# An operand stage with one measured norm, expert slots split 128+64 rows, and loads placed in the stage ahead

**Profile.** How to read it: one execution, slowest core, us unless ns; L and a number is a source line. 1 busy time by engine, 2 the same in 40 slices (tenths; PEclk the granted TensorE clock), 3 DMA queues, 4 the chain that set the end, 5 groups by cost and what they waited for, 6 DMA issues and landing times. The chain is left out here.

```text
span 2493.3 us, 49652 instructions
## 1 busy us (share of the span) xinstructions
PE 1826.6 (73%) x19296; PEld 1439.9 (58%) x19297; DVE 1328.3 (53%) x2824; ACT 843.0 (34%) x1633; POOL 409.2 (16%) x406
## 2 busy tenths in 40 slices
PE   6999945656498846699995159992886739964695
PEld 6999921312377633244444159992564739963695
DVE  4565449698255557787763213333578475534232
ACT  5555525253000000177773023331443214411121
POOL 0000015335000010100000422222000335502221
PEclk9999968878699966599997579996887555575898
DMA  2000020000000011312205211113111140016112
GB/s 112 18 26 18 1 67 0 0 1 0 12 1 0 0 31 47 74 34 47 49 17 162 111 44 41 41 41 91 29 20 16 32 96 0 1 36 194 44 41 86
DMA packets 103224, 104.79 MB, mean 42 GB/s; under 512 B 41748, under 2 KB 93009, under 8 KB 102483
## 3 DMA queue, kind: packets, MB, share of 16 engines
q1 hardware_dynamic: 95828, 84.40, 13.3%
q0 software_dynamic: 6720, 13.80, 1.6%
q10 hardware_dynamic: 576, 5.31, 0.5%
HBM read 76.31 MB, written 34.67 MB: 45 GB/s over the span
## 5 line engine op out<-in xcount | busy, mean ns | idle before, releaser
L306 PE MATMUL img_out<-img_w,img_feat 128*128 128x192 f32 x1728 | 287.3, 330 | 27.5 <-ACT img_feat L286 24.2
L306 PEld LDWEIGHTS img_out<-img_w,img_feat 128*128 128x128 f32 x1728 | 286.7, 193 | 27.4 <-ACT img_feat L286 23.9
L1140 DVE TENSOR_REDUCE att_peak<-att_bank 128x1 f32<-128x512 f32 x240 | 153.1, 684 | 42.4 <-PE att_bank L1250 42.0
L1194 ACT ACTIVATE att_probs<-att_bank 128x512 f32<-128x512 f32 x240 | 131.9, 610 | 70.6 <-PE att_bank L1262 70.4
L241 DVE SCALAR_TENSOR_TENSOR img_rest<-img_x,img_back,img_whole 128x1024 f32<-128x1024 f32 x60 | 77.1, 1284 | 125.0 <-ACT img_whole L273 124.9
L1721 PE MATMUL moe_slots_bank<-moe_slots_xT,moe_slots_wide 96*128 96x128 f32 x1152 | 139.2, 278 | 2.0 <-ACT moe_slots_xT L1689 2.0
L1721 PEld LDWEIGHTS moe_slots_bank<-moe_slots_xT,moe_slots_wide 96*128 96x128 f32 x1152 | 137.3, 195 | 2.7 <-issue 2.7
L420 POOL TENSOR_TENSOR txt_read<-txt_state,txt_c_row 128x1536 f32<-128x1536 f32 x32 | 110.0, 3437 | 174.7 <-DVE txt_state L501 174.7
L1250 PE MATMUL att_bank<-att_k,att_q 96*128 96x512 bf16 x480 | 123.5, 323 | 14.1 <-DMA att_k<-qk_rows 12.3
L604 PE MATMUL txt_bank<-txt_read,all_ident 128*128 128x512 f32 x192 | 103.5, 681 | 32.4 <-POOL txt_read L420 32.4
L1262 PE MATMUL att_bank<-att_q,att_k 99*128 99x512 bf16 x480 | 113.8, 303 | 1.9 <-ACT att_probs L1194 1.0
(11 more groups left out here) (424 smaller groups left out, 3899.5 us busy)
## 6 DMA issues: line engine op xcount, KB each, us to landing
moe_w<-in_moe_w SPq DMA_DIRECT2D x16, 576.0 KB
ffn_w<-in_ffn_w SPq DMA_DIRECT2D x16, 576.0 KB
qk_rows<-qk_parts SPq DMA_DIRECT2D x8, 720.0 KB, 6.0
att_q<-qk_rows SPq DMA_DIRECT2D x72, 80.0 KB, 2.8
att_k<-qk_rows SPq DMA_DIRECT2D x72, 80.0 KB, 3.3
img_x<-in_x SPq DMA_DIRECT2D x20, 256.0 KB, 2.9
moe_x_rows<-in_moe_blank SPq DMA_DIRECT2D x1, 4632.0 KB, 17.4
moe_slots_x<-moe_x_rows SPq DMA_DIRECT2D x48, 96.5 KB, 1.9
```

The costliest lines, as they stand in the source:

```text
L306: ins = nc.tensor.matmul(out[:, t, 0:C], feat[:, g % RING, part, t * P:(t + 1) * P], w[:, k, :], start=(k == 0), stop=(k == KTILES - 1))
L1140: ring.take(nc.vector.tensor_reduce(peak[:, j, s, 0:1], bank[:, slot, :], AX.X, ALU.max))
L1194: ring.take(nc.scalar.activation(probs[:, m % KEEP, j, 0:UNIT], bank[:, slot, :], ACT.Exp, scale=float(D) ** -0.5))
```

**Starting point.**

| what | value |
|---|---|
| median of 3 runs | 2484.48 us (2482.19 to 2487.05) |
| profiled execution, its time / its span | 2495.26 us / 2493.3 us |
| TensorE busy | 1826.6 us (73%) |
| VectorE busy | 1328.3 us (53%) |
| ScalarE busy | 843.0 us (34%) |
| GpSimd busy | 409.2 us (16%) |

**Reference program.**

```python
h = concatenate([tok(x), txt(x_txt)])
h = h + performer(layernorm(h))
# layer 0: x = layernorm(h)
x = x + attention(layernorm(x, ln1_g, ln1_b), Wqkv, Wproj)
x = x + moe(layernorm(x, ln2_g, ln2_b))          # top 2 of 8 experts
h = h + x
h = h + delta_mix(layernorm(h))
# layer 1: xt = layernorm(h); gate picks one of 8 experts
h = h + (gelu(xt @ w1[e] + b1[e]) @ w2[e] + b2[e])
# in both expert layers w1[e] is 192 x 768 and w2[e] is 768 x 192
```

**Modification.**

1. Picture and text: the loads of the picture stage change their order and queue; the text's word lookup, its weights and its selection matrix are loaded in the picture stage, where also the embedding rows are gathered. A small sine runs ahead of the first features.
2. Performer: its three weights are loaded in the text stage.
3. `load` sends a tensor whose number of rows is no multiple of 16 as two transfers.
4. Operand stage: the mean and variance of a row are measured once, and the scale of the second norm is calculated from the first variance. ScalarE makes the first two parts of the split and the values, VectorE the remainder and the third part. The next batch's norm stands between the pieces. The parts have two buffers, and the first batch's stacked operands are loaded here.
5. Expert slots: a slot's 192 channels are 128 rows and 64 rows. The 64-row weights of three blocks lie on partitions 0 to 63, those of the other three on 64 to 127. The six blocks have a bank each. In the second expert stage the bias goes into the GELU.
6. The mixing stage's three masks and the vectors of the first routing are among the stage's loads, with no block of their own. Routing waits for its loads later.

```diff
@@ image_embedding, sync engine
-                sp.dma_start(freq[:, :], io["freq"]).then_inc(fixed_in, 16)
-                sp.dma_start(shift[:, :], io["sincos_shift"]).then_inc(fixed_in, 16)
                 for n in range(PAIRS_OF_B * JC):
...
                     for half in range(2):
                         sp.dma_start(x[:, n % 2, half * NI:(half + 1) * NI], io["x"][(pair * 2 + half) * JC + c]).then_inc(x_in[n % 2], 16)
+                    if n < 2:
+                        for part in range(n * 2, n * 2 + 2):
+                            tiles = slice(W_SPLIT[part - 1] if part else 0, W_SPLIT[part])
+                            sp.dma_start(w[:, tiles, :], io["tok_w"][:, tiles, :]).then_inc(w_parts[part], 16)
+                    if n == 2:
+                        sp.dma_start(ident[:, :], io["ident"]).then_inc(ident_in, 16)
+                        sp.dma_start(words.ids[:, :], io["ids"]).then_inc(ids_in, 16)
+                        sp.dma_start(pick[:, :, :], io["pick"]).then_inc(pick_in, 16)
+                    if n == 3:
+                        for l in range(LAYERS):
...
+                                sp.dma_start(dst, io[name][l]).then_inc(weights_in, 16)
@@ image_embedding, gpsimd
+                pool.wait_ge(rows_ready, 1)
+                for b in range(B):
+                    nc.gpsimd.indirect_dma_start(out=h[:, b * TB + TB - 1, :], out_offset=None, in_=io["emb"],
+                                                 in_offset=bass.IndirectOffsetOnAxis(ap=words.rows[:, b:b + 1], axis=0)).then_inc(words_in, 16)
@@ image_embedding, scalar
-                start = 0
-                for part, (end, arrived) in enumerate(zip(W_SPLIT, w_parts)):
-                    act.dma_start(w[:, start:end, :], io["tok_w"][:, start:end, :]).then_inc(arrived, 16)
-                    start = end
+                act.dma_start(freq[:, :], io["freq"]).then_inc(fixed_in, 16)
+                act.dma_start(shift[:, :], io["sincos_shift"]).then_inc(fixed_in, 16)
                 act.wait_ge(fixed_in, 32)
+                nc.scalar.activation(warm[:, :], shift[:, :], ACT.Sin)
@@ text_embedding, sync engine
-                sp.dma_start(ids[:, :], io["ids"]).then_inc(ids_in, 16)
-                sp.dma_start(pick[:, :, :], io["pick"]).then_inc(fixed_in, 16)
...
+                sp.wait_ge(performer_in, load(sp, perf_w.pairs, performer_in))
@@ load
     for dst, src in pairs:
-        idx = tuple(slice(None) for _ in dst.shape)
-        sp.dma_start(dst[idx], src).then_inc(sem, 16)
-    return 16 * len(pairs)
+        rows, cut = dst.shape[0], whole(dst)
+        others = tuple(slice(None) for _ in dst.shape[1:])
+        sp.dma_start(dst[(slice(0, cut),) + others], src[(slice(0, cut),) + others]).then_inc(sem, 16)
+        if cut < rows:
+            sp.dma_start(dst[(slice(cut, rows),) + others], src[(slice(cut, rows),) + others]).then_inc(sem, 16)
+    return 16 * transfers_of(pairs)
@@ performer, vector
-                dve.wait_ge(loaded, LOADED)
+                norm_rows(nc, dve, own, z, lambda s: h[:, s, :], 0)
                 dve.wait_ge(set_up, 4)
-                norm_rows(nc, dve, own, z, lambda s: h[:, s, :], 0)
@@ attention_operands, vector: new
+                def scales(b):
+                    once, twice = scale[:, 0, :], scale[:, 1, :]
+                    own.step(nc.vector.tensor_scalar(once, mv[:, :, 1], EPS, None, ALU.add))
+                    own.step(nc.vector.reciprocal(once, once))
+                    own.step(nc.vector.tensor_tensor(var[:, :], mv[:, :, 1], once, ALU.mult))
+                    own.step(nc.vector.tensor_scalar(var[:, :], var[:, :], EPS, None, ALU.add))
+                    own.step(nc.vector.reciprocal(var[:, :], var[:, :]))
+                    nc.vector.tensor_tensor(twice, var[:, :], once, ALU.mult).then_inc(scale_ready, 1)
+                def remainder(b, j):
+                    n = b * QK_EACH + j
+                    dve.wait_ge(first_ready, n + 1)
+                    nc.vector.tensor_tensor(rest[:, n % 4, :], product(n), part(b, j, 0), ALU.subtract).then_inc(rest_ready, 1)
+                def third(b, j):
+                    n = b * QK_EACH + j
+                    dve.wait_ge(second_ready, n + 1)
+                    nc.vector.tensor_tensor(part(b, j, 2), rest[:, n % 4, :], part(b, j, 1), ALU.subtract).then_inc(third_ready, 1)
...
+                for b in range(B):
+                    for j in range(QK_EACH):
+                        remainder(b, j)
+                        if j >= 1:
+                            third(b, j - 1)
+                        if b + 1 < B:
+                            if j == 0:
+                                own.wait()
+                                moments(b + 1)
+                            if j == 2:
+                                scales(b + 1)
+                            if j == 3:
+                                normed(b + 1, 1)
+                            if j == 5:
+                                normed(b + 1, 0)
+                    third(b, QK_EACH - 1)
@@ attention_operands, scalar: new
+                for b in range(B):
+                    if b >= 2:
+                        act.wait_ge(stored[b % 2], 32 * (b // 2))
+                    for j in range(QK_EACH):
+                        first(b, j)
+                        if j >= 1:
+                            second(b, j - 1)
+                        if j == 3 and b + 1 < B:
+                            roots(b + 1)
+                    second(b, QK_EACH - 1)
+                    if b + 1 < B:
+                        columns(b + 1)
+                    values(b)
@@ attention_operands, sync engine: new
+                    if b == 1:
+                        sp.wait_ge(stored[0], 32)
+                        for g in range(LOTS):
+                            stacks.load(sp, qk_rows, g)
@@ run_slots, tensor
-                def widen(i, c):
+                def widen(i, c, exists):
+                    if exists(-1):
+                        pe.wait_ge(hT_ready, i * 2)
                     pe.wait_ge(wide_ready, i + 1)
                     pe.wait_ge(xT_ready, i * 2 + 2)
-                    for part, (f0, f1) in enumerate(PARTS_OF_FF):
-                        for f in range(f0, f1):
-                            for half in range(2):
-                                n = rows if half else CH
-                                ins = nc.tensor.matmul(bank[:, UP[c] + part, (f - f0) * P:(f - f0 + 1) * P], wide[0:n, c, half, f * P:(f + 1) * P],
-                                                       xT[0:n, c, half, :], start=(half == 0), stop=(half == 1))
-                        ins.then_inc(up_psum, 1)
+                    for f in range(FFT):
+                        nc.tensor.matmul(bank[:, f, 0:P], wide[:, c, f * P:(f + 1) * P], xT[:, c, 0, :], start=True, stop=False)
+                    for f in range(HALF_FFT):
+                        at = FF + f * P
+                        for part, rows in enumerate((slice(0, REST), slice(REST, P))):
+                            ins = nc.tensor.matmul(bank[:, part * HALF_FFT + f, 0:P], wide[rows, c, at:at + P], xT[rows, c, 1, :], start=False, stop=True)
+                            if f == HALF_FFT - 1:
+                                ins.then_inc(up_psum, 1)
@@ run_slots, scalar
+                            f0 = part * HALF_FFT
+                            if k == 2:
+                                nc.scalar.activation(hT[:, c, f0:f0 + HALF_FFT, :], bank[:, f0:f0 + HALF_FFT, 0:P], ACT.Gelu).then_inc(hT_ready, 1)
+                                continue
+                            for f in range(f0, f0 + HALF_FFT):
+                                ins = nc.scalar.activation(hT[:, c, f, :], bank[:, f, 0:P], ACT.Gelu, bias=shift[:, c, f:f + 1])
+                            ins.then_inc(hT_ready, 1)
@@ delta_attention
-        with nc.Block() as block:
-            @block.sync
-            def _(sp):
-                sp.wait_ge(masks_in, load(sp, ((mask, io["head_mask"]), (upto, io["upto"]), (unit, io["head_unit"])), masks_in))
-        mix_paths(nc, h, part, delta_weight, kq, values, v_rows, ident, io)
+        masks = ((mask, io["head_mask"]), (upto, io["upto"]), (unit, io["head_unit"]))
+        mix_paths(nc, h, part, delta_weight, kq, values, v_rows, masks, ident, io)
```

More of the change, by code:

```diff
@@ L160, in split_bf16 @@
     return nc.vector.tensor_tensor(parts[2], rest, parts[1], ALU.subtract)
+LAYERS = 2
+VOCAB = 8000
+DI = 2 * C
+FT = DI // P
+STATES = 16
+RANK = C // STATES
+BC = 2 * STATES
+COPIED = 3 * BC
+XD = COPIED + RANK
+TAPS = 4
+CONV_W, CONV_B, DT_B, A_LOG, SKIP, PARAMS = 0, 4, 5, 6, 22, 23
+TXT = B * NT
+MAX_LOG_RATE, MAX_DELTA = 66.0, 1e9
 BANDS = 6
@@ L708, with whole, transfers_of @@
 COPIES = 4
+DMA_ROWS = 16
+def whole(dst):
+    rows = dst.shape[0]
+    return rows if rows < DMA_ROWS else rows - rows % DMA_ROWS
+def transfers_of(pairs):
+    return sum(1 if whole(dst) == dst.shape[0] else 2 for dst, _ in pairs)
```

(92 more changed lines are left out.)

405 lines of the change are left out of this document (184 added, 221 removed).

**Forecast.** Waits at stage starts, VectorE in the operand stage and TensorE in the expert slots were taken as bounds. Gains of 12+14+25+10+12+56+25+8 = 162 us take 2484 to 2322 us, range 2288 to 2362.

**Effect.** Change in run time: -6.4%.

The kernel after the change takes 2330.41 us (median of 4 runs, 2319.37 to 2336.50) against 2485.51 us before on the same chip: a ratio of 0.9358, with a 95% interval of 0.9337 to 0.9380. The profiled execution has a span of 2330.0 us, where the one before had 2493.3: 163.3 us less.

A forecast was written before the change was run, and what follows sets the result against it.

The forecast's parts named there:

- the two expert stages: Expert slots, TensorE-bound: six full-height and six 64-row matmuls replace twelve; 25 us gained in 48 slots, 8 in 28.
- the picture stage: Picture stage start: with the picture ahead of the weights, first matmul at about 11.5 us, not 24.23; 12 us gained.
- the routings: Heads of both routings: each loses a block or a wait; 12 us gained together.
- the mixing stage with the delta chunks: Mixing stage start, 12.86 us wait: cutting the 97-row load and dropping the separate mask block gives 10 us.
- A batch's period: Operand stage, VectorE: two passes and values to ScalarE, one norm gone, next threaded in; 20 to 22 us, from 32.
- The operand stage's head: Operand stage: one norm less ahead, early operands; with faster batches and no norm behind the last, first score 56 us sooner.
- Half-height matmuls overlap: Expert slots' up-projection: 64-row pairs on different rows expected to overlap, as the delta stage's 32x32 matmuls do.
- its quarter of 35: 48-slot expert stage: a quarter of the up-projection's 139.2 us is 35; less switching, 25 us gained.
- The performer's 27 us: Performer's norm waited 27.19 us for its last weight; loaded during the text it waits for none: 25 us gained.
- The text: Text's first norm, 12.85 us wait for gathered rows: lookup and weights move into the image stage; 14 us gained.

**Why the forecast was right in its sum and wrong in parts.**

The forecast was 2322 us (2288 to 2362), and 2330.41 was measured. The sum held because errors of opposite sign met, and that is luck: the two expert stages gave 14.7 us less than said, the picture stage 5.4 more, the routings 3.1 more, and the mixing stage with the delta chunks 10.4 more.

**The main cause.** The largest part of the 155 us is the operand stage of the attention: from 148.8 to 97.8 us. Three periods from batch to batch took 95.7 us before (first to last store, 912.94 to 1008.67) and 52.8 after (first store at 856.19, last piece ready at 909.0); what lies behind them fell from 14.5 to 8.2 us, what lies ahead only from 38.6 to 36.7. With the two casts of a piece put back on VectorE and all the rest as after, the stage took 110.5 us. So 12.7 of the 51.0 us are ScalarE's share of the split, and 38.3 come with the rest of the change to this stage.

Of that rest the traces show this much. A batch took 32.0 us before, with VectorE busy for 23.1; with the casts put back it took 22.0, with VectorE busy for 18.65. That is 4.4 us less work in each batch, with one norm in place of two and the values on ScalarE, and 5.6 us less idle time: before, a batch's products waited for two norms, their transposes and columns, and VectorE then waited 5.9 us for the first product; after, the next batch's single norm stands between the pieces of this one, with two buffers for columns and parts. At the end of the stage, the kernel before ran norms, transposes and columns a fifth time for its four batches, without use, from 1008.71 to 1022.01 us; the forecast had counted on their end. What one norm less, its place, the buffers and the values weigh singly was not separated, and neither was the clock: in the last of the three periods the mean granted clock of TensorE was 0.66 of full speed before, 0.89 with the casts put back and 0.91 after.

**A batch's period: near in size, but only in part a matter of VectorE's passes.** The forecast saw a batch held up on VectorE by four passes over eight pieces and two norms in sequence. With two passes and one norm gone and the other norm threaded in, it expected 20 to 22 us a batch. A batch took 18 to 20 us, and with all four passes back on VectorE still only 21 to 22: the two passes are worth 2 to 4 of the 12 to 14 us. VectorE was not full before, busy for 99.8 of the stage's 148.8 us.

**The operand stage's head: the step failed.** The forecast had one norm less ahead of the first score, and nothing in its place. The first transposes came 15.4 us after the stage's start, before as after. Before, the first norm started 6.6 us into the stage, when GpSimd's fill of 6.50 us was done. After, it started at once, but two scalings of five columns took 4.58 and 6.10 us instead of 0.17, and ended with GpSimd's fills of 6.50 and 6.49 us. With the fills moved behind the first norm both took 0.17 us, the transposes came after 5.05, and the stage was 5.5 us shorter. The change itself dropped the wait for the first fill and moved the second fill into this stage. Still, the first score came 59.9 us sooner relative to the stage's start (97.95 us in place of 157.8) where 56 had been said: the faster batches covered what the fills took. The next stage took 3.9 us longer behind its first score, so the two together gave 55.9.

**Half-height matmuls overlap: right in mechanism, too large in size.** With the six 64-row matmuls run one side after the other the kernel took 2355.69 us, 25 more, and a slot 4.85 us, as before the change; with alternating sides it took 4.53. The forecast's ground for it was weak, though: it took 1920 matmuls of 32 rows, 236 ns each, in 76.0 us for an overlap of different rows, but the up-projection's 1152 matmuls of 96 rows, 278 ns each, fill only 139.2 us, and those cannot lie on different rows. The records overlap in any case; it is the order of the sides that shows the gain. And 25 and 8 us were forecast for the two expert stages, and 15.6 and 2.7 came. The term that was mis-sized is the change of height. With three changes there and back in each slot, and the same matmuls, a slot took 5.31 us: 0.39 us for each. One remains in each slot. In the first expert stage's 48 slots that makes 18.7 us by this price, where the forecast had taken 10 off its quarter of 35; what is left, 16, is near the 15.6 that came. In the second expert stage most slots took 4.6 us, and the first two cost 3.0 us more than before: their two up-projections took 4.4 us each, where those before took 4.7 and 2.75, and the granted clock of TensorE in the stage's first 17 us was 0.53 where it had been 0.76. Why the clock differed there no run tests.

The Trainium skill, "TensorEngine Tiling (Array Packing)", section "Key Properties", says that "Changing tiling mode (not just tile) drains the TensorE". The trace agrees, and shows the price for these matmuls: 0.39 us there and back.

**The performer's 27 us: right in size, and there was a second cure.** The wait fell from 27.19 us to the 1.30 of a barrier, and the stage by 23.7 us. But loading those weights in the performer's own stage, with the 97-row tensors cut into 96 rows and 1, left a wait of 5.81 us and a time of 2328.56 us, no difference that can be measured; without the cut as well the wait was 26.72 us and the time 2363.43. The cut cured most of the wait, and the load's earlier place the rest, which the kernel's time does not show.

**The picture, the text, the mixing stage, the routings.** The picture's first matmul came at 9.19 us, where it had come at 24.23 and 11.5 was said, and the stage fell by 17.4 us where 12 were said; no run tests which of the reordered loads did it. The text fell by 13.8 where 14 were said. The routings gave 15.1 for 12. The mixing stage's start gave 12.2 for 10, for the reason that was given: with one transfer for each 97-row tensor 9.5 us of it returned. Another 8.2 us between there and the projection stage were not forecast and are not explained. Of these, 5.0 are in the mixing batches, where the mean granted clock was 0.76 of full speed before and 0.78 after, which is in the right direction, and no run here tests it; 3.2 are in the delta chunks, at 0.50 in both. Some of it may be no effect of the change at all, since the execution that was profiled before was 9.75 us above the median of its kernel.

**What to carry to other kernels.**

A stage that waits for VectorE is not always bound by VectorE's work: look for its idle time within one item, here 8.9 of 32.0 us, and at whether what comes before its items can stand between them, before sharing the work out. Look at the end of a loop too, for work that prepares an item that does not come. Before moving a load earlier, look at its rate: a transfer at a small part of the others' rate is cured where it stands, here by cutting 97 rows into 96 and 1. Count how often the height of the matmuls changes per item, and look for tiny VectorE operations that end at the same instant as a GpSimd fill.

**What the runs showed of the hardware.**

- A VectorE scaling of 128x5 elements takes 0.17 us alone and waited up to 6.10 us while GpSimd filled a buffer; a reciprocal (0.19 us) and a product of two tensors (0.17 us) ran during the same fill. The Trainium skill, "SBUF — State Buffer", section "Who interferes with whom", says that some VectorE operations, scalings among them, can use ports that they share with GpSimd, and that the one that comes second is then blocked for the whole instruction of the first. The trace agrees.
- Six float32 matmuls of 64 rows took 0.87 us when they alternated between the two halves of the partitions and 1.20 us when they did not; the six of 128 rows ahead of them took 1.43 us. One change of height there and back cost 0.39 us.
- A transfer of a 97-row tensor moved 20 to 27 GB/s. Cut into 96 rows and 1, the same bytes moved at up to 413.
